# Routed expert units: rows turned by the transfer, double PSUM tiles, short products first, no carry operation

**Profile.** How to read it: one execution, slowest core, us unless ns; L and a number is a source line. 1 busy time by engine, 2 the same in 40 slices (tenths; PEclk the granted TensorE clock), 3 DMA queues, 4 the chain that set the end, 5 groups by cost and what they waited for, 6 DMA issues and landing times. The chain is left out here.

```text
span 1202.8 us, 25710 instructions
## 1 busy us (share of the span) xinstructions
PE 1067.4 (89%) x8503; PEld 759.7 (63%) x8504; DVE 899.0 (75%) x2723; ACT 562.9 (47%) x1076; POOL 665.3 (55%) x682
## 2 busy tenths in 40 slices
PE   5978999487189999899899899699999999989997
PEld 4968789477056666565566566366666666655655
DVE  6999867222368878888788787478888888875798
ACT  1243542222255555656455454156566656653332
POOL 0124422000138777877778676148878788875453
PEclk9989899788689999999999999899999999999999
DMA  8686686988788534534333211634444444435996
GB/s 310 215 281 219 227 282 164 240 155 205 184 183 208 138 92 119 151 107 124 94 104 107 83 59 50 216 105 129 139 139 137 132 137 149 140 99 169 315 296 219
DMA packets 204100, 199.01 MB, mean 165 GB/s; under 512 B 69832, under 2 KB 182730, under 8 KB 203718
## 3 DMA queue, kind: packets, MB, share of 16 engines
q1 hardware_dynamic: 169280, 145.31, 43.5%
q0 software_dynamic: 19488, 39.17, 9.6%
q10 hardware_dynamic: 15206, 12.93, 4.1%
HBM read 123.82 MB, written 74.65 MB: 165 GB/s over the span
## 5 line engine op out<-in xcount | busy, mean ns | idle before, releaser
L1760 POOL DMA_INDIRECT parts<-unit_yu,unit_token x208 | 225.6, 1084 | 59.9 <-issue 58.4
L1325 POOL DMA_INDIRECT routed<-rows_w,slot x198 | 216.5, 1094 | 64.1 <-issue 63.9
L1177 PE MATMUL pso<-ffn_w_hi,hh 128*128 128x192 f16 x456 | 114.7, 252 | 29.2 <-DVE hl L1507 23.7
L1502 DVE SCALAR_TENSOR_TENSOR hf<-psu,sg 128x512 f32<-128x512 f32 x114 | 78.7, 691 | 79.1 <-PE psu L1162 47.6
L442 POOL TENSOR_TENSOR e_rs<-e_ve,mhalf 98x8 f32<-98x8 f32 x16 | 49.8, 3111 | 138.3 <-DVE e_ve L680 133.7
L1249 ACT ACTIVATE sg<-psg 128x512 f32<-128x512 f32 x114 | 68.1, 598 | 105.0 <-PE psg L1162 104.6
L1177 PE MATMUL pso<-ffn_w_hi,hl 128*128 128x192 f16 x456 | 114.8, 252 | 0.0
L1177 PE MATMUL pso<-ffn_w_lo,hh 128*128 128x192 f16 x456 | 114.8, 252 | 0.0
L1162 PE MATMUL psg<-xt,ffn_w_hi 128*128 128x512 f16 x342 | 113.2, 385 | 0.0
L1162 PE MATMUL psu<-xt,ffn_w_hi 128*128 128x512 f16 x342 | 111.7, 381 | 0.0
L512 PE MATMUL ps<-w,area 128*98 128x192 f32 x528 | 100.1, 334 | 0.0
(11 more groups left out here) (248 smaller groups left out, 3038.4 us busy)
## 6 DMA issues: line engine op xcount, KB each, us to landing
unit_xu<-routed SPq DMA_DIRECT2D x53, 392.0 KB
end_part<-parts SPq DMA_DIRECT2D x48, 384.0 KB, 5.4
area<-in_xa_dram SPq DMA_DIRECT2D x33, 392.0 KB, 5.2
area<-in_xb_dram SPq DMA_DIRECT2D x33, 392.0 KB, 6.2
resid<-spare ACTq DMA_DIRECT2D x32, 294.0 KB
hin<-resid SPq DMA_DIRECT2D x24, 384.0 KB
yin<-mixed SPq DMA_DIRECT2D x96, 96.0 KB
area<-tap_pairs SPq DMA_DIRECT2D x12, 600.2 KB
```

The costliest lines, as they stand in the source:

```text
L1177: last = nc.tensor.matmul(o, hx[m % 2][:, ts], wd[k][:, m], start=(a == 0 and m == 0 and t % 2 == 0), stop=(a == 2 and m == NSH - 1), skip ...
L1325: nc.gpsimd.indirect_dma_start(out=routed[:, :], out_offset=bass.IndirectOffsetOnAxis(ap=slot[q][:, k, t:t + 1], axis=0), in_=rows_w[q][:, ...
L1502: nc.vector.scalar_tensor_tensor(out=hf[i][:], in0=psu[:, i], scalar=1.0 / SCALE, in1=sg[i][:], op0=ALU.mult, op1=ALU.mult).then_inc(s["hf ...
L1760: nc.gpsimd.indirect_dma_start(out=parts[:, :], out_offset=bass.IndirectOffsetOnAxis(ap=token[q][:, k:k + 1], axis=0), in_=y[q][:, k, :], ...
```

**Old kernel.**

| | before |
|---|---|
| median of 3 runs | 1205.99 us |
| profiled execution's own time | 1204.63 us |
| its span | 1202.8 us |
| busy over the span | PE 89%, DVE 75%, ACT 47%, POOL 55% |
| 800 to 1000 us of it, the middle of the units | PE 100%, DVE 86%, ACT 62%, POOL 80%, DMA engines 48%, 138 GB/s |
| first load of a unit's rows, by the chain of waits | 771.90 us |
| last unit's down products, by the chain of waits | 1080.35 to 1083.44 us |
| last scatter begins | 1090.32 us |

**Reference program.**

```python
probs = jax.nn.softmax(x @ router_w, axis=-1)
gates, idx = jax.lax.top_k(probs, 2)
gates = gates / jnp.sum(gates, axis=-1, keepdims=True)
g = jax.nn.silu(jnp.einsum('bsd,edh->bseh', x, w_gate))
u = jnp.einsum('bsd,edh->bseh', x, w_up)
expert_out = jnp.einsum('bseh,ehd->bsed', g * u, w_down)
routed = jnp.einsum('bse,bsed->bsd', dense_g, expert_out)
shared = jax.nn.silu(x @ ws_gate) * (x @ ws_up) @ ws_down
return alpha * shared + (1.0 - alpha) * routed
```

**Modification.** The rows of a unit come from HBM by a transposing transfer straight into one of four buffers, and the words by a transfer of their own; TensorE's transposes and the copies out of PSUM are gone. Gate, up and short have two PSUM tiles each. The short products and what follows from them come first on every engine, and the down products go by operand, short part first. In the straight units GpSimd's `carry` operation is gone; in the looped ones it stays.

```diff
@@ setup
-        xu = [sb(f"xu{i}", [128, NT, RX // 2], U32) for i in range(2)]
-        xt = [sb(f"xtu{i}", [128, 3, UNIT], F16) for i in range(2)]
+        XB = 4
+        xt = [sb(f"xtu{i}", [128, 3, UNIT], F16) for i in range(XB)]
...
-        psg = ctx.enter_context(nc.psum_tensor("u_gate", [128, 512], F32))
...
+        psg = ctx.enter_context(nc.psum_tensor("u_gate", [128, 2, 512], F32))
+        psu = ctx.enter_context(nc.psum_tensor("u_up", [128, 2, 512], F32))
+        psc = ctx.enter_context(nc.psum_tensor("u_short", [128, 2, 512], F32))
@@ SyncE
-            def load(i, q):
-                wait(sp, "xt_ps", 2 * (i - 1))
-                wait(sp, "words_ready", i - 1)
+            def load(i, q, k, landed):
+                wait(sp, "h0_ready", i - (XB if isinstance(i, int) else 2) + 1)
                 at = table(nc.sync, 0, i)
-                sp.dma_start(xu[q][:], routed[bass.ds(at, UNIT)].rearrange("(t p) d -> p t d", p=128)
-                             ).then_inc(s[f"x_in{q}"], 16)
+                sp.dma_start_transpose(xt[k][:], routed[bass.ds(at, UNIT), 0:XW // 2].bitcast(F16)
+                                       ).then_inc(s[f"x_in{k}"], 16)
+                sp.dma_start(words[:, bass.ds(i * NT, NT)],
+                             routed[bass.ds(at, UNIT), XW // 2:RX // 2].rearrange("(t p) d -> p t d", p=128)
+                             ).then_inc(s[f"w_in{k}"], 16)
@@ TensorE
-            def transposes(i, q):
...
-            def up(i, q):
+            def up(i, q, k, landed):
                 col = table(nc.tensor, 1, i)
-                pe.wait_ge(s["xt_d"], i + 1)
-                pe.wait_ge(s["xt_a"], i + 1)
-                wait(pe, "h0_ready", i)
-                wait(pe, "h1_ready", i)
-                for k, (ps, done) in enumerate(((psg, "g_ps"), (psu, "u_ps"), (psc, "c_ps"))):
+                pe.wait_ge(s[f"x_in{k}"], landed)
+                wait(pe, "h0_ready", i - 1)
+                for ps, n, done in ((psc, 2, "c_ps"), (psg, 0, "g_ps"), (psu, 1, "u_ps")):
...
-                pe.wait_ge(s["h0l_ready"], i + 1)
                 pe.wait_ge(s["h1l_ready"], i + 1)
-                prods = ((h0h, 0, 4 * HE), (h0h, 1, 4 * HE), (h0l, 0, 4 * HE), (h1s, 0, 4 * HE + D),
-                         (h1s, 1, 4 * HE + D))
-                for k in range(NT):
-                    for m, (h, part, off) in enumerate(prods):
+                prods = ((h1s, 0, 4 * HE + D), (h1s, 1, 4 * HE + D), (h0h, 0, 4 * HE), (h0h, 1, 4 * HE),
+                         (h0l, 0, 4 * HE))
+                for m, (h, part, off) in enumerate(prods):
+                    if m == 2:
+                        pe.wait_ge(s["h0h_ready"], i + 1)
+                    if m == 4:
+                        pe.wait_ge(s["h0l_ready"], i + 1)
+                    for k in range(NT):
...
-            def body(i, q):
-                up(i, q)
-                transposes(i + 1, 1 - q)
-                if not (isinstance(i, int) and i == 0):
+            def body(i, q, k, landed):
+                up(i, q, k, landed)
+                if isinstance(i, int) and i == 0:
+                    pe.wait_ge(sems["out_ready"], 2 * NOW)
+                else:
                     down(i - 1, 1 - q)
@@ GpSimd
-                wait(pool, "turn", i)
-                nc.gpsimd.tensor_tensor(carry[:], const[:], const[:], ALU.add).then_inc(s["turn"], 1)
+                if not isinstance(i, int):
+                    pool.wait_ge(s["turn"], 32 * i)
+                    nc.gpsimd.tensor_tensor(carry[:], const[:], const[:], ALU.add).then_inc(s["turn"], 32)
                 for k in range(NT):
                     nc.gpsimd.indirect_dma_start(
@@ VectorE
-            def keep_words(i, q):
...
-            def x_out(i, q):
...
+            def body(i, q, k, landed):
+                dve.wait_ge(s[f"w_in{k}"], landed)
+                dve.wait_ge(s["sg1_ready"], i + 1)
+                nc.vector.scalar_tensor_tensor(out=h1[q][S], in0=psc[S, q], scalar=1.0 / SCALE, in1=sg1[S],
+                                               op0=ALU.mult, op1=ALU.mult).then_inc(s["h1_ready"], 1)
                 dve.wait_ge(s["sg0_ready"], i + 1)
                 dve.wait_ge(s["u_ps"], i + 1)
-                nc.vector.scalar_tensor_tensor(out=h0[q][:], in0=psu[:], ...
+                nc.vector.scalar_tensor_tensor(out=h0[q][:], in0=psu[:, q], ...
-                x_out(i + 1, 1 - q)
-                keep_words(i + 1, 1 - q)
+                dve.wait_ge(s["h1h_ready"], i + 1)
+                nc.vector.tensor_tensor(h1s[q][0:H1], h1[q][S], h1s[q][S], ALU.subtract).then_inc(s["h1l_ready"], 1)
                 dve.wait_ge(s["h0h_ready"], i + 1)
                 nc.vector.tensor_tensor(h0l[q][:], h0[q][:], h0h[q][:], ALU.subtract).then_inc(s["h0l_ready"], 1)
```

More of the change, by code:

```diff
@@ L1039, in shared_expert @@
                  "rows_in0", "rows_in1", "h2_ready", "stats_ready", "mv_ready", "nm_ready", "ve_ready", "rs_ready", "nb_ready", "xn_ready",
-                 "xhi_ready", "xlo_ready", "xt_ps", "xt_0", "xt_a", "lg_ps", "lg_ready", "route", "th_ready",
+                 "xhi_ready", "xlo_ready", "xt_ps", "xt_0", "xt_a", "lg_ps", "route", "th_ready",
                  "g_ps", "u_ps", "sg_ready", "hf_ready",
@@ L1587, in routed_experts @@
         token = [sb(f"token{i}", [128, NT], U32) for i in range(2)]
-        xu = [sb(f"xu{i}", [128, NT, RX // 2], U32) for i in range(2)]
-        x16 = [x[:].bitcast(F16) for x in xu]
-        xt = [sb(f"xtu{i}", [128, 3, UNIT], F16) for i in range(2)]
+        XB = 4
+        xt = [sb(f"xtu{i}", [128, 3, UNIT], F16) for i in range(XB)]
         words = sb("words", [128, NU * NT, 4], U32)
@@ L1598, in routed_experts @@
         y = [sb(f"yu{i}", [128, NT, D]) for i in range(2)]
-        psg = ctx.enter_context(nc.psum_tensor("u_gate", [128, 512], F32))
[L1600 to L1603, removed]
+        psg = ctx.enter_context(nc.psum_tensor("u_gate", [128, 2, 512], F32))
+        psu = ctx.enter_context(nc.psum_tensor("u_up", [128, 2, 512], F32))
+        psc = ctx.enter_context(nc.psum_tensor("u_short", [128, 2, 512], F32))
         pso = ctx.enter_context(nc.psum_tensor("u_out", [128, 2, 512], F32))
-        px16 = [psx[:, i].bitcast(F16) for i in range(2)]
-        names = ("x_in0", "x_in1", "xt_ps", "xt_d", "xt_a", "words_ready", "parts_ready", "meta", "g_ps", "u_ps", "c_ps", "sg0_ready",
+        names = ("x_in0", "x_in1", "x_in2", "x_in3", "w_in0", "w_in1", "w_in2", "w_in3", "parts_ready", "meta", "g_ps", "u_ps", "c_ps", "sg0_ready",
                  "sg1_ready", "h0_ready", "h1_ready", "h0h_ready", "h0l_ready", "h1h_ready", "h1l_ready", "down",
@@ L1620, in schedule @@
             for i in range(STRAIGHT):
-                body(i, i % 2)
-            with eng.Fori(STRAIGHT // 2, n) as j:
+                body(i, i % 2, i % XB, 16 * (i // XB + 1))
+            with eng.Fori(0, n - STRAIGHT // 2) as j:
                 for i in range(2):
-                    body(2 * j + i, i)
+                    body(2 * j + (STRAIGHT + i), i, i, 16 * j + 16 * (STRAIGHT // XB + 1))
         def table(eng, row, i):
@@ L1637, in sync @@
             n = pairs(nc.sync, sp)
-            def load(i, q):
-                wait(sp, "xt_ps", 2 * (i - 1))
-                wait(sp, "words_ready", i - 1)
+            def load(i, q, k, landed):
+                wait(sp, "h0_ready", i - (XB if isinstance(i, int) else 2) + 1)
                 at = table(nc.sync, 0, i)
-                sp.dma_start(xu[q][:], routed[bass.ds(at, UNIT)].rearrange("(t p) d -> p t d", p=128)
-                             ).then_inc(s[f"x_in{q}"], 16)
+                sp.dma_start_transpose(xt[k][:], routed[bass.ds(at, UNIT), 0:XW // 2].bitcast(F16)
[3 more added lines that the diff above has]
+                             ).then_inc(s[f"w_in{k}"], 16)
             schedule(n, sp, load)
-            load(2 * n, 0)
             return n
@@ L1653, in tensor @@
             pe.wait_ge(sems["ranks_read"], NBLK)
-            def transposes(i, q):
[L1656 to L1659, removed]
-                    for k in range(NT):
[L1661 to L1664, removed]
-            def up(i, q):
-                col = table(nc.tensor, 1, i)
-                pe.wait_ge(s["xt_d"], i + 1)
-                pe.wait_ge(s["xt_a"], i + 1)
-                wait(pe, "h0_ready", i)
-                wait(pe, "h1_ready", i)
-                pe.wait_ge(s["begun"], 1)
-                for k, (ps, done) in enumerate(((psg, "g_ps"), (psu, "u_ps"), (psc, "c_ps"))):
-                    a, b = k * 128, 2 * HE + k * 128
+            def up(i, q, k, landed):
+                col = table(nc.tensor, 1, i)
+                pe.wait_ge(s[f"x_in{k}"], landed)
+                wait(pe, "h0_ready", i - 1)
+                for ps, n, done in ((psc, 2, "c_ps"), (psg, 0, "g_ps"), (psu, 1, "u_ps")):
+                    a, b = n * 128, 2 * HE + n * 128
                     prods = ((0, a, 0), (1, a, 0), (0, a, 2), (0, b, 1), (1, b, 1))
```

(67 more changed lines are left out.)

**Forecast.** It took GpSimd's scatters and TensorE, both full, to bound the unit stage. A 5.4 us beat saves 0.28 us over 52 units, some 14 us, less 2 us for the first transfer: 1206 - 12 = 1194 us, range 1174 to 1212.

**After the run.** The kernel now needs 1.7% less time.

The changed kernel takes 1183.34 us (median of 10 runs, 1176.53 to 1189.15) against 1203.02 us for the kernel before on the same chips (10 runs, 1198.33 to 1210.54): a ratio of 0.9828, 95% interval 0.9799 to 0.9857, so 1.7% faster, some 20 us.

What follows compares the result with a forecast made beforehand.

Steps and rivals of the forecast that it cites:

- GpSimd and TensorE are both full, and both must become shorter before the stage does: Unit stage: GpSimd's four scatters take 5.69 us a unit, TensorE is 100% busy at the same beat; both must shorten.
- TensorE's relief, and with it the two evacuations, bring GpSimd nothing by themselves: Unit stage: TensorE loses 0.85 us a unit, VectorE and ScalarE two evacuations; that alone brings GpSimd nothing.
- The 0.85 us put on them: TensorE's twelve transposes: 29.8 us over 35 units, 0.85 us a unit; without them TensorE could go at about 4.9 us.
- The carry operation costs 0.09 us a unit, about 4 us: GpSimd in the straight units: dropping the carry operation saves 0.09 us a unit, about 4 us in 48 units.
- Half of the 0.48 us of the held scatter comes back: GpSimd's 1.45 us scatter, begun inside a VectorE subtraction, is 0.48 us longer than its neighbours; half of that returns.
- 5.1 us, forecast for a beat without a hold: GpSimd's four scatters a unit: 5.1 us without the 0.48 us hold, 5.6 with all of it; 5.4 was taken.
- the sum: Unit stage: 0.28 us a unit over 52 units, some 14 us, less 2 us for the first transfer; 12 us gained.
- The first transposing transfer loses 2 us: Start of the unit stage: the first transposing transfer lands a few microseconds later than the plain one, 2 us lost.
- The way to a slower kernel, a transposing transfer that holds its queue for over a beat: Row loads: at 6.3 us a transfer, 52 units lose 0.6 us each, about 1237 us; slower by over 0.5%: 0.17.

**Why the prediction was right or wrong.**

The direction was right, and 1183.34 us lies inside the forecast of 1174 to 1212, but the gain was mis-sized: 12 us were forecast (1.0%), 1.7% was measured (1203.02 to 1183.34 us). And the reason given for it was wrong.

The main cause of the gain is that the change took VectorE's copy of the turned rows out of a closed ring of VectorE and ScalarE that set the pace of the units: VectorE's gates, ScalarE's scaling and silu, VectorE's product, copy, subtractions, gates. In the trace before it went round in 5.69 us with nothing idle in it but VectorE's wait for ScalarE; in the trace after, without the copy, in 4.98. Shortening this copy alone, in the kernel before, made it 0.7% faster (ratio 0.9929, 0.9903 to 0.9956). An operation of the same length put into the ring of the changed kernel took half of the gain away (0.9917 instead of 0.9828). The copy alone is thus 8.5 of the 20 us; the rest needed it to go first, and then TensorE and GpSimd, which stood close behind the ring, to become shorter as well.

- *GpSimd and TensorE are both full, and both must become shorter before the stage does.* This is the step that failed. Neither set the pace. Half of TensorE's transposes left out changed nothing (ratio 1.0003, 0.9979 to 1.0027), though TensorE was shown as busy for 100% of the time. GpSimd without its carry operation changed nothing either (0.9987, 0.9957 to 1.0017, and 5.69 us from one unit's scatters to the next as before), and then waited for VectorE's output. GpSimd looked full because its delay was elastic: a scatter that started inside a VectorE subtraction took 1.45 us instead of 0.97, and this took up the time that it would have waited for.
- *TensorE's relief, and with it the two evacuations, bring GpSimd nothing by themselves.* For TensorE alone that is so, but for another reason than was given; for VectorE's copy it is wrong. TensorE was next in line: with only the copy short the pace stopped at 5.56 us, with half of the transposes gone too it came to 5.36 and the stage was 15.9 us shorter (in the timed runs the two, 0.9929 and 0.9906, are not clear of each other). So the transposes are worth something only behind the copy. The 0.85 us put on them is a mean of records that overlap the next product; from their start to that product's start 0.67 us pass (902.19 to 902.86).
- *The carry operation costs 0.09 us a unit, about 4 us.* In the kernel before it costs nothing that the pace shows. In the changed kernel GpSimd sets the pace, and putting the operation back made the stage 10.5 us longer (ratio to before 0.9892 instead of 0.9828, with intervals that just overlap): 0.10 us a unit directly, and as much again from scatters held more.
- *Half of the 0.48 us of the held scatter comes back, and the time from one unit's scatters to the next, the beat, falls to 5.4 us.* The mean beat was 5.36, and the time above 0.97 us in held scatters fell from 22.2 to 9.8 us over 52 units, 0.24 us a unit. The number was right, and 5.1 us, forecast for a beat without a hold, is what the unheld units show (5.11). That is the limit after the change; what kept the kernel before from reaching it was the ring: with the carry operation left out its holds went too (scatters of 984 ns on the mean, not 1086), and the beat stayed at 5.69. So half was a guess that luck made good. The term was also taken too small: 0.09 and 0.24 us add up to 0.33, some 17 us over 52 units, where the sum has 0.28 and 14; 17.7 were measured in the run of scatters.
- *The first transposing transfer loses 2 us.* This term had the wrong sign. The first transfer took 3.95 us by the chain of waits, where the plain one took 3.07; but the first scatter came 5.4 us earlier behind it. Before, unit 1's gate products began at 785.27, 2.2 us after unit 0's short products had ended; after, unit 1's short products follow at 779.32 without a gap, and the transposes and the copies ahead of both units are gone. Some 0.8 us of the 5.4 are TensorE's clock: in both profiled executions it was at half (1.2 GHz) for 6.8 us here, after TensorE had stood idle for over 4 us, but unit 0's fifteen products took 6.3 us before and 5.5 after. Which of the other parts gave how much was not tried. With 17.7 us in the run of scatters and 2.5 at its end these 5.4 make the 25.6 us of the profiled executions; the sum had 14 - 2, so this term is the one most mis-sized.
- *The way to a slower kernel, a transposing transfer that holds its queue for over a beat*, did not come: the transfers take 1.5 us to issue (median, 2.5 at most) and in the units TensorE waited for rows only at the start (5.4 us in two waits).

What stays open: how much the second PSUM tiles and the new order of the products are worth by themselves. The ring fell by 0.71 us, about what the copy took (0.72). The kernel before with half of its transposes and a short copy still lacked 10 us of the stage's gain, and the carry operation, put back into the changed kernel, cost about that much; that nothing is left for the tiles and the order is argued from these two numbers and not shown.

**What to carry to other kernels.**

An engine without idle time is not proof of a limit: before a pace is put down to it, follow one round of the whole unit through all engines and look for the ring that closes on itself; here it ran over two engines of which one was 62% busy. Where several limits stand within a tenth of a microsecond of each other, an edit that takes one away is worth only the distance to the next, and the same small operation is free or expensive depending on which of them holds.

**What the hardware showed that was not expected.**

A scatter of GpSimd that begins inside a VectorE subtraction of two SBUF tiles is held. Over the traces before and after the change, the scatters that began with more than 0.15 and up to 0.64 us of the subtraction left took the rest of it and 0.84 to 0.87 us more (0.26 left: 1.11; 0.39: 1.23; 0.60: 1.45; 0.64: 1.49 us). Those that began within 0.04 us of the subtraction's own start took 0.97 us (21 in the trace after), as did those that began inside the copy out of PSUM (43 before) or inside a product with one operand in PSUM (50 before, 53 after), 0.97 to 1.00 us, and those that had begun before a subtraction and were still under way when it started (43 before, 39 after). So what counts is what VectorE is doing when the scatter starts. The Trainium skill, "SBUF — State Buffer", Who interferes with whom, says that a VectorE instruction with two SBUF inputs contends with a GpSimd instruction that reads SBUF, and that issue order decides who is blocked; the trace agrees, with the 1.45 us beside the 0.97. For VectorE's two-port modes the Trainium skill says in the same section that the other engine is blocked for the whole instruction. It does not say so of a subtraction, but the numbers here look like it: the scatter ends a fixed 0.85 us or so behind the subtraction.

This hold is why GpSimd appeared locked to the others: in the trace before nearly every unit's hold was 0.47 to 0.48 us, just what was missing between the 5.21 us that four scatters and the carry operation take when none is held (the shortest unit of the changed kernel with the operation put back) and 5.69.
